# Two-layer graph attention: the buffer of gathered source rows with four groups of four steps instead of two

## What was changed

The buffer `got` has four groups in place of two, so a group of the batch has its own place, and each of the 16 gathers of a batch has its own semaphore, which rises once a batch. A gather waits for the message product four groups back in place of two.

```diff
-        got = K.sb("got", [P, 2, GROUP, 2, D])
+        got = K.sb("got", [P, GPB, GROUP, 2, D])
...
-        got_in = [K.gather_sem(C.root, f"got_in{i}") for i in range(2 * GROUP)]
+        got_in = [K.gather_sem(C.root, f"got_in{i}") for i in range(BATCH)]
...
                 for g in range(GPB):
-                    wait_alone(pool, msg_ready, k * GPB + (g - 1), passed)
+                    wait_alone(pool, msg_ready, k * GPB + (g + 1 - GPB), passed)
                     for j in range(GROUP):
-                        n = g % 2 * GROUP + j
+                        n = g * GROUP + j
                         pool.indirect_dma_start(
-                            got[:, g % 2, j, :, :].rearrange("p f d -> p (f d)"), None, C.source_tab,
-                            bass.IndirectOffsetOnAxis(ap=index[:, par, g * GROUP + j:g * GROUP + j + 1], axis=0)
+                            got[:, g, j, :, :].rearrange("p f d -> p (f d)"), None, C.source_tab,
+                            bass.IndirectOffsetOnAxis(ap=index[:, par, n:n + 1], axis=0)
                         ).then_inc(got_in[n], 16)
...
                         for j in range(GROUP):
-                            pe.wait_ge(got_in[g % 2 * GROUP + j], k0 * (16 * GPB // 2)
-                                       + (par * GPB // 2 + g // 2 + 1) * 16)
-                            last_mm = pe.matmul(z_ps[g % 2][:, j, 0:D], C.ident[:, :], got[:, g % 2, j, 0, :],
+                            pe.wait_ge(got_in[g * GROUP + j], k * 16 + 16)
+                            last_mm = pe.matmul(z_ps[g % 2][:, j, 0:D], C.ident[:, :], got[:, g, j, 0, :],
                                                 start=False, stop=True, skip_group_check=True)
...
-                    dve.tensor_tensor(msg[:, par, g * GROUP:(g + 1) * GROUP, 0:D], got[:, g % 2, :, 1, :],
+                    dve.tensor_tensor(msg[:, par, g * GROUP:(g + 1) * GROUP, 0:D], got[:, g, :, 1, :],
                                       z_ps[g % 2][:, :, D:2 * D], ALU.mult).then_inc(msg_ready, 1)
```

## What the kernel has to compute

```python
xj = x[src]
xi = x[dst]
attn_in = jnp.concatenate([xj, rf, xi], axis=-1)      # rf = rel_emb[edge_type]
h = jax.nn.leaky_relu(attn_in @ A1_w[l] + A1_b[l], negative_slope=0.2)
e = h @ A2_w[l] + A2_b[l]
alpha = segment_softmax(e, dst, n)
gate = jax.nn.sigmoid(edge_conf * G_w[l] + G_b[l])
base_msg = (xj @ Wv_w[l] + Wv_b[l]) * rf
msg = (alpha * gate)[:, None] * base_msg
agg = jax.ops.segment_sum(msg, dst, num_segments=n)
x = jax.nn.relu(agg + x @ W0_w[l] + W0_b[l])
```

## Where the time went without the edit

| what | value |
| --- | --- |
| median of 3 runs | 7903.31 us (7898.26 to 7906.32) |
| span of the profiled execution | 7930.5 us |
| TensorE matmul busy | 6038.0 us (76%) |
| VectorE busy | 5353.8 us (68%) |
| ScalarE busy | 3711.5 us (47%) |
| GpSimd busy | 4926.4 us (62%) |
| HBM traffic | 113 GB/s mean over the span |

### Its profile

The page is one execution under the profiler, slowest core; times in us unless marked ns, Lnnn a source line. Parts: engine busy times, 40 slices in busy tenths (PEclk is TensorE's granted clock), DMA queues, the critical chain, the costliest instruction groups (busy, mean ns, idle before and its releaser), DMA issues. The chain is left out here.

```text
span 7930.5 us, 194551 instructions
## 1 busy us (share of the span) xinstructions
PE 6038.0 (76%) x46725; PEld 5005.7 (63%) x46725; DVE 5353.8 (68%) x15840; ACT 3711.5 (47%) x19399; POOL 4926.4 (62%) x5032
## 2 busy tenths in 40 slices
PE   1589999999999958999999999996155555555554
PEld 0278888888888835888888888885133333333332
DVE  3878888888888877888888888887533333333334
ACT  0367777777777744777777777775000000000002
POOL 0066667666666614766666666663277777777771
PEclk9999999999999979999999999997555555555556
DMA  5344454445445434455445444454322222222223
GB/s 122 104 129 140 138 140 138 137 139 140 137 140 140 135 106 139 137 140 141 137 139 139 141 138 138 139 138 122 101 53 53 53 53 53 53 53 53 53 53 107
DMA packets 709911, 894.58 MB, mean 113 GB/s; under 512 B 326064, under 2 KB 455000, under 8 KB 709848
## 3 DMA queue, kind: packets, MB, share of 16 engines
q0 software_dynamic: 214032, 548.99, 25.0%
q1 hardware_dynamic: 495815, 344.88, 16.0%
HBM read 824.24 MB, written 68.91 MB: 113 GB/s over the span
## 5 line engine op out<-in xcount | busy, mean ns | idle before, releaser
L927 POOL DMA_INDIRECT a_got<-source_tab,a_index x3328 | 3323.6, 999 | 1514.0 <-issue 1002.2
L964 PE MATMUL a_z_ps<-rel_tabs,a_hot 128*128 128x256 bf16 x16640 | 2387.2, 275 | 55.6 <-DVE a_hot L1069 39.9
L1331 PE MATMUL s_sum_ps<-s_got,s_sel 128*128 128x129 f32 x3328 | 1148.2, 478 | 1125.4 <-DVE s_sel L1347 910.7
L1313 POOL DMA_INDIRECT s_got<-h_tab,s_index x1664 | 1584.4, 952 | 509.9 <-issue 434.4
L1331 PEld LDWEIGHTS s_sum_ps<-s_got,s_sel 128*128 128x128 f32 x3328 | 800.9, 318 | 1472.6 <-DVE acc L1357 705.3
L964 PEld LDWEIGHTS a_z_ps<-rel_tabs,a_hot 128*128 128x128 bf16 x16640 | 1466.6, 98 | 253.4 <-issue 64.1
L1357 DVE TENSOR_TENSOR acc<-acc,s_sum_ps 128x129 f32 x1664 | 481.9, 290 | 1332.3 <-PE s_sum_ps L1331 1215.6
L1069 DVE TENSOR_SCALAR a_hot<-a_row_sb,iota_part 128x512 bf16<-128x512 bf16 x3336 | 1234.6, 371 | 183.1 <-DMA a_row_sb<-row_tab 182.5
L974 PE MATMUL a_z_ps<-a_got,ident 128*128 128x128 f32 x6656 | 1079.0, 292 | 256.0 <-DMA a_got<-source_tab,a_index 249.0
L1015 ACT ACTIVATE a_msg<-a_msg,a_wgt 128x128 f32<-128x128 f32 x3328 | 1064.4, 403 | 155.6 <-DVE a_wgt L1139 155.6
L1101 DVE SCALAR_TENSOR_TENSOR acc<-acc,a_shrink,a_sum_ps 128x129 f32 x3328 | 1109.9, 334 | 9.3 <-DVE acc L1101 2.4
(11 more groups left out here) (194 smaller groups left out, 5218.7 us busy)
## 6 DMA issues: line engine op xcount, KB each, us to landing
a_row_sb<-row_tab SPq DMA_DIRECT2D x834, 256.0 KB
a_got<-source_tab,a_index POOLq DMA_INDIRECT x3328
s_got<-h_tab,s_index POOLq DMA_INDIRECT x1664, 2.5
source_tab<-n_out SPq DMA_DIRECT2D x196, 128.0 KB, 1.7
own_tab<-n_out SPq DMA_DIRECT2D x196, 64.0 KB, 1.5
m_own<-own_tab SPq DMA_DIRECT2D x28, 448.0 KB, 3.7
a_gate<-gate_tab SPq DMA_DIRECT2D x416, 8.0 KB
skip_tab<-l_other SPq DMA_DIRECT2D x1, 6272.0 KB
```

What stands on the lines that cost most here:

```text
L927: pool.indirect_dma_start(got[:, g % 2, j, :, :].rearrange("p f d -> p (f d)"), None, C.source_tab, bass.IndirectOffsetOnAxis(ap=index[:, ...
L964: pe.matmul(z_ps[g % 2][:, j, :], hot[:, g % 2, pack, j, :], C.rel_tabs[:, n, :, :].rearrange("p f d -> p (f d)"), start=(n == 0 and j % 2 ...
L1313: pool.indirect_dma_start(got[:, g, j, 0:D], None, C.h_tab, bass.IndirectOffsetOnAxis(ap=index[:, par, n:n + 1], axis=0)).then_inc(got_in[ ...
L1331: mm = pe.matmul(sum_ps[j // 2][:, j % 2, 0:AW], sel[:, g % 2, j, :], got[:, g, j, :], start=True, stop=True)
```

## Measured

The edit saved 1.8% of the run time.

The changed kernel takes 7759.58 us (median; 7758.31 to 7760.55) against 7902.16 us before (four runs each): a ratio of 0.9818, 95% interval 0.9805 to 0.9832, or 142.6 us less. That is inside the range, near its upper end: two thirds of the 210 us that were forecast. The profiled execution has a span of 7758.8 us.

The account below looks back on a forecast made before the run. TensorE was taken to bound the attention loop; removing its 249 us wait for gathered rows, less near 40 us expected back, saves about 210 us: 7903 - 210 = 7693 us, range 7630 to 7770.

Parts of the forecast that it names:

- the range: Forecast time of the changed kernel: 7630 to 7770 us around 7693; faster by over 0.2% with chance 0.93.
- the 210 us that were forecast: Whole kernel: saving from earlier gathers, 249 us of TensorE waiting less near 40 us expected back.
- TensorE lost 249 us: Attention loop, both layers: identity matmuls wait 249.0 us for gathered rows, all of it on TensorE's path.
- GpSimd needs 5.2 us a group: Attention loop gathers: each costs 0.999 us plus about 0.30 us of issue, so 5.2 us a group.
- TensorE's 5.44: Attention loop: TensorE works 5.44 us of each group's 5.76 us, so GpSimd can run ahead.
- the rows are always there: Identity matmuls: with gathers up to two groups earlier, gathered rows should always be ready for TensorE.
- 15% of the gain, near 40 us: VectorE's row-key waits, about 1.0 us each: shorter groups do not shrink that transfer, so near 40 us of wait returns.
- The other side: Early gathers take row-key loads' DMA share, 1.0 us waits double, TensorE loses to one-hots; near 7940 us; slower: chance 0.03.

## Review

### Why the prediction was right in its direction and too large in its gain

**Right: gathers started too late, and the earlier start is what helps.** The forecast said that TensorE lost 249 us because a gather could start only when TensorE could begin the same group. The kernel went from 7902.2 to 7759.6 us (ratio 0.9818) while TensorE's wait for gathered rows went from 249.0 to 124.7 us. With the four buffers and the separate semaphores kept but the old, late start put back, it took 7914.1 us, 0.9996 of the kernel before (7914.6 us when measured beside it): the earlier start is what counts.

**Wrong: that GpSimd needs 5.2 us a group and so stays ahead of TensorE's 5.44.** This is the step that failed, and with it the conclusion that the rows are always there. The forecast took the gather's 0.999 us from the kernel before as a constant. It became 1.098 us, and with the issue gaps GpSimd needs 5.62 us a group, the same as the period of 5.59 us in the stretch looked at. There, between 800 and 1200 us, GpSimd waits for nothing any more: none of its 286 gathers begins more than about 0.3 us after the one before has ended. Half of TensorE's wait (124.7 us) stays, so 142.6 us were saved and not 210.

**The cause of the shortfall** is that a gather's issue on GpSimd is held up when VectorE runs an instruction with two SBUF inputs around its start: a gather takes 0.95 us undisturbed, 1.37 us on average if it meets the selector comparison and 1.99 us if it meets a scan. Before, the start of a group's gathers hung on VectorE's message product two groups back, and none of the 802 gathers counted between 820 and 1980 us met a scan and 57 met the selectors; running freely, 48 and 124 of 829 did; with the four buffers kept and the late start put back it was 1 and 56 of 802. It was shown by moving one operand of the selectors, the sign product and the scans from SBUF to PSUM in the changed kernel: the mean gather fell to 0.961 us, TensorE's wait for gathers from 124.7 to 1.7 us, and the time to 7709.6 us, 205 us under the kernel before measured beside it (7914.6) in place of 142.6. The three operands were moved together, so what each is worth in time is not shown. The row-key loads were the same in that run, so they are not what held the gathers. The Trainium skill states on its page "SBUF — State Buffer", section "Who interferes with whom", that a VectorE instruction with two SBUF inputs contends with a GpSimd instruction that reads SBUF. The trace agrees, 1.99 us against 0.95; that it is the read of the gather's index list which is held was not tried by itself.

**Wrong: that 15% of the gain, near 40 us, comes back as VectorE waits for row keys.** That did not happen: VectorE's wait for row keys went from 182.5 down to 118.0 us, and TensorE's wait for one-hots stayed at 40.0 us. The allowance was placed on the wrong engine; its size was too small as well, since 124.7 of the 249 us were left over. That the time still fell inside the range, near its upper end, is in part luck: the 40 us held back for the row keys covered part of what the longer gathers took. With the operands in PSUM the saving, 205 us, came near the 210 forecast, but by another sum: the wait for rows was gone (1.7 us), and 137 us more than before (18.1 to 154.9) went into a wait for VectorE's sums.

**The other side** was said to be that gathers running ahead crowd the row-key loads, and that the kernel ends slower, near 7940 us. It ended faster, and the fall of the row-key wait and the same DMA share (0.50 before, 0.49 after, between 800 and 1200 us) speak against the crowding.

**What the hold-ups cost before the change** is little: with the operands in PSUM and two groups of buffers the kernel took 7882.3 us, 0.9961 of the kernel before (7914.6 us beside it), though its gathers fell to 0.952 us. TensorE still waited 236.7 us. A slow issue mattered much only after the late start had been taken away.

### What to carry to other kernels

When a deeper buffer lets an engine run ahead, its cost per item has to be looked at again, not copied: what it met by its old waits and what it will meet when it runs freely are different neighbours. An engine forecast to be 5.2 against 5.44 us has only 4% to spare, and a look at the spread of its durations (0.95 us for most gathers, up to 2.2 for some) and at what VectorE runs in the long ones (all 57 gathers that met the selectors were over 1.05 us) would have shown the risk before. Where GpSimd issues gathers without a pause, give VectorE's instructions with two inputs one of them in PSUM if a bank is to be had; here it was worth another 62 us.

### What the runs showed of the hardware

- The hold-up is of the whole chain, not of one instruction: a gather that began with the two scans and the selectors back to back behind it took 2.03 us, about 1.1 us more, and ended 0.82 us after the last of them (1015.43 against 1014.61 us).
- The instructions with both inputs in SBUF did it most: selectors, scans, sign product. The message product (one input in PSUM) did not: in the kernel before, 104 of the gathers counted had it running 0.3 us after their start, with a mean of 0.95 us.
- A one-hot (one bf16 tensor and a scalar per partition, both in SBUF) goes with a longer gather as well, by less and only when the gather starts with it: 250 gathers of the kernel before with a one-hot running 0.3 us after their start have a mean of 0.95 us, but with the operands in PSUM the 111 gathers with a one-hot that began between 0.2 us before and 0.05 us after their start have 1.06 us. No run here took the one-hots out to try it.
- With nothing in the way GpSimd gives out one gather of 128 rows in 0.95 us, and the next begins 0.30 us later.
